# Experts' stage: a later weight request, VectorE one unit ahead with the moments, and token parts of 6 and 10 units

## The diff under test

The two requests for the experts' weights move on ScalarE's queue from the start of the stage to behind unit 2. ScalarE copies the tokens of unit u+1 before it takes the square root of unit u, and VectorE takes the moments of unit u+1 before it finishes unit u (`mv` and `rstd` have two buffers). The parts have 6 and 10 units in place of 8 and 8, so 48 scatters come first and 80 are issued between additions; there are 55 and 87 tiles in place of 71 and 71. TensorE's walk over the units stays, but for the place of the first ranking. `ranks` shares PSUM with `xT_ps`, and `xT` and `hidden` share SBUF with the chunks of x.

```diff
-SEGMENTS = 2
-SEG_UNITS = 16 // SEGMENTS
+SEGMENT_UNITS = (6, 10)
...
-            act.dma_start(all_w[:, 0:E // 2], experts[:, 0:E // 2]).then_inc(weights, 16)
-            act.dma_start(all_w[:, E // 2:], experts[:, E // 2:]).then_inc(weights, 16)
...
-            for u in range(units):
+            def keep_tokens(u):
                 act.wait_ge(pe_t.sem, pe_t.upto(0, f"turned{u}"))
...
                 nc.scalar.copy(x_tok[u % 3][:], turned[u % 2][:]).then_inc(act_t.done(f"tok{u}"), 1)
+
+            def deviation(u):
                 act.wait_ge(dve_t.sem, dve_t.upto(0, f"eps{u}"))
-                nc.scalar.activation(rstd[:], rstd[:], ACT.Sqrt).then_inc(act_t.done(f"std{u}"), 1)
-                if u == SEG_UNITS - 1:
+                nc.scalar.activation(rstd[:, u % 2], rstd[:, u % 2], ACT.Sqrt).then_inc(act_t.done(f"std{u}"), 1)
+
+            keep_tokens(0)
+            for u in range(units):
+                if u + 1 < units:
+                    keep_tokens(u + 1)
+                deviation(u)
+                if u == 2:
+                    act.dma_start(all_w[:, 0:E // 2], experts[:, 0:E // 2]).then_inc(weights, 16)
+                    act.dma_start(all_w[:, E // 2:], experts[:, E // 2:]).then_inc(weights, 16)
+                if u == SEGMENT_UNITS[0] - 1:
                     exponent(0)
...
-            for u in range(SEG_UNITS):
-                unit(u)
-            route(0)
-            for u in range(SEG_UNITS, units):
-                unit(u)
+            moments(0)
+            for u in range(units):
+                if u + 1 < units:
+                    moments(u + 1)
+                finish(u)
+                if u == SEGMENT_UNITS[0] - 1:
+                    route(0)
             route(1)
```

More of the change, by code:

```diff
@@ L1 @@
+import itertools
 from contextlib import ExitStack
@@ L1556, in _ @@
             schedule(v, turn)
-SEGMENTS = 2
-SEG_UNITS = 16 // SEGMENTS
-SEG_BLOCKS = SEG_UNITS * 4
+SEGMENT_UNITS = (6, 10)
+SEGMENTS = len(SEGMENT_UNITS)
+UNIT_AT = (0,) + tuple(itertools.accumulate(SEGMENT_UNITS))
+SEG_BLOCKS = tuple(4 * n for n in SEGMENT_UNITS)
+MOST_BLOCKS = max(SEG_BLOCKS)
 SLOT_TILE = 128
-SEG_TILES = (SEG_BLOCKS * P * 2 + EXPERTS * (SLOT_TILE - 1)) // SLOT_TILE
-TILES = SEGMENTS * SEG_TILES
+SEG_TILES = tuple((n * P * 2 + EXPERTS * (SLOT_TILE - 1)) // SLOT_TILE for n in SEG_BLOCKS)
+TILE_AT = (0,) + tuple(itertools.accumulate(SEG_TILES))
+TILES = TILE_AT[-1]
 WIDTH = 256
@@ L1574, in ffn_phase @@
 def ffn_phase(nc, x_dram, out_dram, slots, cleared, experts, gate_w, gate_b, ones_mean, ones, before, identity, ramp, restart, names):
-    E, H, B4, NB, M = EXPERTS, HALVES, 4, SEG_BLOCKS, 4
+    E, H, B4, NB, M = EXPERTS, HALVES, 4, MOST_BLOCKS, 4
     units = UNITS
@@ L1588, in ffn_phase @@
         all_w = sb("all_w", [P, E, EXPERT_ROW])
-        first_rows = sb("first_rows", [P, NB * ROW])
-        rows = [first_rows[:].rearrange("p (b w) -> p b w", w=ROW), sb("rows", [P, NB, ROW])[:]]
+        first_rows = sb("first_rows", [P, max(SEG_BLOCKS[0] * ROW, 3 * EXPERT_ROW)])
+        rows = [first_rows[:, 0:SEG_BLOCKS[0] * ROW].rearrange("p (b w) -> p b w", w=ROW), sb("rows", [P, SEG_BLOCKS[1], ROW])[:]]
         w_buf = [first_rows[:, i * EXPERT_ROW:(i + 1) * EXPERT_ROW] for i in range(3)]
@@ L1596, in ffn_phase @@
         mean_sb, ones_sb, before_sb, ident = (sb(n, [P, P]) for n in ("mean", "ones", "before", "ident"))
-        ramp_sb = sb("ramp", [P, SEG_TILES])
+        ramp_sb = sb("ramp", [P, max(SEG_TILES)])
         restart_sb, steps_sb = sb("restart", [P, NB * E]), sb("steps", [P, NB * E])
-        names_sb = sb("names", [P, SEGMENTS, NB], I32)
+        names_sb = sb("names", [P, BATCH * TOKENS // P], I32)
         stats = sb("stats", [P, B4, 6])
-        mv = sb("mv", [P, B4, 2])
-        rstd = sb("rstd", [P, B4])
-        prob = [sb(f"prob{s}", [P, NB, E]) for s in range(SEGMENTS)]
+        mv = sb("mv", [P, 2, B4, 2])
+        rstd = sb("rstd", [P, 2, B4])
+        prob = [sb(f"prob{s}", [P, SEG_BLOCKS[s], E]) for s in range(SEGMENTS)]
         top, total = sb("top", [P, NB]), sb("total", [P, NB])
@@ L1610, in ffn_phase @@
         low, high = sb("low", [P, NB]), sb("high", [P, NB])
-        index = [sb(f"index{s}", [P, 2, NB], I32) for s in range(SEGMENTS)]
-        passed = sb("passed", [P, SEG_TILES, E])
+        of_block, of_block_expert, of_expert_block = (top, total, low, high), (eq, count, first, rest, chosen, slot), (per_block, upto_block)
+        index = [sb(f"index{s}", [P, 2, SEG_BLOCKS[s]], I32) for s in range(SEGMENTS)]
+        passed = sb("passed", [P, max(SEG_TILES), E])
         filled = sem("filled")
-        of_tile = sb("of_tile", [P, SEG_TILES])
+        of_tile = sb("of_tile", [P, max(SEG_TILES)])
         owner = sb("owner", [P, TILES], I32)
         xt = [sb(f"xt{i}", [P, ROW]) for i in range(5)]
-        xT = [sb(f"xT{i}", [P, H, P]) for i in range(2)]
-        hidden = [sb(f"hidden{i}", [P, M, P]) for i in range(2)]
+        xT = [x_ch[1][:, i, 0:H * P].rearrange("p (k n) -> p k n", n=P) for i in range(2)]
+        hidden = [x_ch[0][:, i].rearrange("p (m n) -> p m n", n=P) for i in range(2)]
         biased = sb("biased", [P, WIDTH])
@@ L1624, in ffn_phase @@
         router = psum("router", [P, 512])
-        ranks = psum("ranks", [P, 2, NB * E])
         xT_ps = [psum(f"xT_ps{i}", [P, 512]) for i in range(2)]
+        ranks = xT_ps
         hid_ps = [turned[0][:].rearrange("p b w -> p (b w)")[:, i * 512:(i + 1) * 512].rearrange("p (m n) -> p m n", n=P) for i in range(2)]
@@ L1636, in ffn_phase @@
         pe_y = Track(ctx, nc, "ffn_pe_y", tile_steps("y"))
-        act_t = Track(ctx, nc, "ffn_act", unit_steps("tok", "std"))
+        act_t = Track(ctx, nc, "ffn_act", [f"tok{u}" if n == "tok" else f"std{u - 1}" for u in range(units + 1) for n in ("tok", "std")
+                                            if (n == "tok" and u < units) or (n == "std" and u)])
         act_route = Track(ctx, nc, "ffn_act_route", [f"exp{s}" for s in range(SEGMENTS)])
@@ L1640, in ffn_phase @@
         act_hid = Track(ctx, nc, "ffn_act_hid", [f"gelu{i}_{m}" for i in range(TILES) for m in range(M)])
-        dve_t = Track(ctx, nc, "ffn_dve", ["gw_mean", "gw_c"] + unit_steps(
-            *[f"stats{j}_" for j in range(B4)], *[f"mv{j}_" for j in range(B4)], "eps", "rstd",
-            *[f"norm{j}_" for j in range(B4)], *[f"logit{j}_" for j in range(B4)]))
+        moments_steps = lambda u: [f"stats{j}_{u}" for j in range(B4)] + [f"mv{j}_{u}" for j in range(B4)] + [f"eps{u}"]
+        finish_steps = lambda u: [f"rstd{u}"] + [f"norm{j}_{u}" for j in range(B4)] + [f"logit{j}_{u}" for j in range(B4)]
+        dve_t = Track(ctx, nc, "ffn_dve", ["gw_mean", "gw_c"] + moments_steps(0) + [
+            n for u in range(units) for n in (moments_steps(u + 1) if u + 1 < units else []) + finish_steps(u)])
         dve_route = Track(ctx, nc, "ffn_dve_route", [f"{n}{s}" for s in range(SEGMENTS) for n in (
@@ L1675, in _ @@
             for i in range(TILES):
-                if i % SEG_TILES == 0:
-                    sp.wait_ge(dealt[i // SEG_TILES], 16 * 2 * NB)
+                if i in TILE_AT:
+                    s = TILE_AT.index(i)
+                    sp.wait_ge(dealt[s], 16 * 2 * SEG_BLOCKS[s])
                 if i >= 5:
@@ L1684, in _, with dealt_by @@
             pool.wait_ge(cleared, 16)
+            def dealt_by(i):
+                return min(2 * SEG_BLOCKS[1], i * 2)
             for s in range(SEGMENTS):
                 pool.wait_ge(dve_route.sem, dve_route.upto(0, f"index_high{s}"))
-                pool.wait_ge(dve_t.sem, dve_t.upto(0, f"norm3_{(s + 1) * SEG_UNITS - 1}"))
+                pool.wait_ge(dve_t.sem, dve_t.upto(0, f"norm3_{UNIT_AT[s + 1] - 1}"))
                 if s == 0:
-                    for blk in range(NB):
+                    for blk in range(SEG_BLOCKS[0]):
                         for c in range(2):
@@ L1693, in _ @@
             for i in range(TILES):
[L1694 to L1697, removed]
+                for k in range(dealt_by(i), dealt_by(i + 1)):
+                    blk, c = k // 2, k % 2
+                    pool.indirect_dma_start(slots, bass.IndirectOffsetOnAxis(index[1][:, c, blk:blk + 1], 0),
+                                            rows[1][:, blk], None).then_inc(dealt[1], 16)
                 if i == 0:
@@ L1733, in rank @@
                 pe.wait_ge(dve_route.sem, dve_route.upto(0, f"chosen{s}"))
-                picked = chosen[:].rearrange("p b e -> p (b e)")
-                nc.tensor.matmul(ranks[:, 0], before_sb[:], picked, start=True, stop=True)
-                nc.tensor.matmul(ranks[:, 1], ones_sb[:], picked, start=True, stop=True).then_inc(pe_route.done(f"ranks{s}"), 1)
+                n = SEG_BLOCKS[s] * E
+                picked = chosen[:].rearrange("p b e -> p (b e)")[:, 0:n]
+                nc.tensor.matmul(ranks[0][:, 0:n], before_sb[:], picked, start=True, stop=True)
```

(119 more changed lines are left out.)

## The computation

```python
def _ln_t(v, eps=1e-5):
    m = jnp.mean(v, axis=-1, keepdims=True)
    s = jnp.var(v, axis=-1, keepdims=True)
    return (v - m) / jnp.sqrt(s + eps)

def _L1_ffn_ref(x, gate_w, gate_b, W1, b1, W2, b2):
    ...
    logits = xf @ gate_w + gate_b
    probs = jax.nn.softmax(logits, axis=-1)
    top2_vals, top2_idx = jax.lax.top_k(probs, 2)
    cw = jnp.zeros((N, Ee), dtype=xf.dtype).at[jnp.arange(N)[:, None], top2_idx].add(top2_vals)
    def step(acc, params):
        w1, bb1, w2, bb2, we = params
        h = jax.nn.gelu(xf @ w1 + bb1, approximate=False)
        y = h @ w2 + bb2
        return (acc + we[:, None] * y, None)
    ...
t = t + _L1_ffn_ref(_ln_t(t), ...)
```

## Baseline

| | before |
|---|---|
| median of three runs | 4137.47 us |
| the profiled execution's own time | 4135.84 us |
| its span in the profile | 4133.8 us |
| PE busy | 3305.9 us (80%) |
| DVE busy | 2532.7 us (61%) |
| ACT busy | 1739.2 us (42%) |
| POOL busy | 1845.0 us (45%) |
| additions to the output, L1704 | 142, 240.9 us of POOL |

### Its profile

The page is one execution under the profiler, slowest core; times in us unless marked ns, Lnnn a source line. Parts: engine busy times, 40 slices in busy tenths (PEclk is TensorE's granted clock), DMA queues, the critical chain, the costliest instruction groups (busy, mean ns, idle before and its releaser), DMA issues. The chain is left out here.

```text
span 4133.8 us, 110095 instructions
## 1 busy us (share of the span) xinstructions
PE 3305.9 (80%) x44204; PEld 2598.6 (63%) x44204; DVE 2532.7 (61%) x4215; ACT 1739.2 (42%) x2820; POOL 1845.0 (45%) x810
## 2 busy tenths in 40 slices
PE   3669999994749999998388787888888556788887
PEld 1259999993329999997144444444444446677776
DVE  4257667675247676675178767777778464454554
ACT  0456666662256666664233333233332112233332
POOL 1047667673017676764133333333333057733333
PEclk9779999997859999999588888888988559999999
DMA  3134444445214444446920000000000444433333
GB/s 139 55 72 102 104 104 102 95 101 161 101 41 94 101 104 102 101 91 168 211 58 17 17 32 17 32 17 17 32 17 22 173 167 94 93 57 56 58 59 48
DMA packets 136493, 334.30 MB, mean 81 GB/s; under 512 B 26160, under 2 KB 92080, under 8 KB 118320
## 3 DMA queue, kind: packets, MB, share of 16 engines
q1 hardware_dynamic: 86304, 245.52, 23.4%
q0 software_dynamic: 31200, 52.78, 6.2%
q10 hardware_dynamic: 18480, 28.75, 2.9%
HBM read 187.12 MB, written 89.91 MB: 67 GB/s over the span
## 5 line engine op out<-in xcount | busy, mean ns | idle before, releaser
L570 POOL TENSOR_SCALAR sa_hy<-sa_hy 128x2048 f32<-128x2048 f32 x66 | 502.4, 7612 | 385.1 <-ACT sa_hy L670 385.1
L1076 POOL TENSOR_TENSOR at_pair<-at_q,at_v 128x1024 f32<-128x1024 f32 (+15 forms) x256 | 355.6, 1392 | 708.1 <-PE at_paired L1246 708.0
L600 PE MATMUL sa_out<-sa_A,cl_v_table 128*128 128x128 f32 x4224 | 526.8, 281 | 2.7 <-DVE sa_A L774 2.7
L600 PEld LDWEIGHTS sa_out<-sa_A,cl_v_table 128*128 128x128 f32 x4224 | 489.8, 193 | 16.4 <-DVE sa_A L774 3.1
L647 PE MATMUL sa_pairs<-sa_hx_own,sa_ahy 128*64 128x128 f32 x8192 | 497.8, 274 | 0.0
L774 DVE COPY sa_A<-sa_pairs 128x1024 f32<-128x1024 f32 x256 | 313.6, 1225 | 264.0 <-PE sa_pairs L647 264.0
L647 PEld LDWEIGHTS sa_pairs<-sa_hx_own,sa_ahy 128*64 128x64 f32 x8192 | 443.2, 137 | 0.0
L1704 POOL DMA_INDIRECT out<-ffn_res,ffn_xt x142 | 240.9, 1697 | 367.6 <-DMA out<-ffn_res,ffn_xt 296.3
L658 ACT COPY sa_scores<-sa_singles 128x512 f32<-128x512 f32 x528 | 281.3, 586 | 213.8 <-PE sa_singles L594 213.8
L567 POOL TENSOR_TENSOR sa_hx<-sa_ramp,cl_where 128x2048 f32<-128x2048 f32 x66 | 239.0, 3621 | 251.2 <-DMA sa_minus_y<-in_minus_y 187.6
L619 PE MATMUL sa_singles<-sa_scores,sa_hy_t 128*64 128x64 f32 x8192 | 288.2, 228 | 28.6 <-issue 17.6
(11 more groups left out here) (305 smaller groups left out, 5817.5 us busy)
## 6 DMA issues: line engine op xcount, KB each, us to landing
sa_wy<-rows_y SPq DMA_DIRECT2D x136, 512.0 KB, 6.4
sa_hx_own<-sa_hx SPq DMA_DIRECT2D x264, 256.0 KB, 4.5
slots<-in_c_empty ACTq DMA_DIRECT2D x1, 18815.0 KB, 107.8
ffn_xt<-slots SPq DMA_DIRECT2D x142, 132.5 KB, 2.1
ffn_all_w<-in_f_experts ACTq DMA_DIRECT2D x2, 4632.0 KB, 19.1
gn_x<-in_x_in SPq DMA_DIRECT2D x4, 2048.0 KB, 14.9
fe_x<-in_x_in SPq DMA_DIRECT2D x16, 512.0 KB, 3.5
base<-fe_base POOLq DMA_DIRECT2D x16, 512.0 KB, 2.9
```

The costliest lines, as they stand in the source:

```text
L570: return nc.gpsimd.tensor_scalar(buf, buf, 1.0, 1.0, ALU.min, ALU.subtract)
L600: mm = nc.tensor.matmul(out_ps[:, 0:P], v_table[:, x], A[:, x], start=(x == 0), stop=(x == HS - 1), skip_group_check=True)
L1076: nc.gpsimd.tensor_tensor(dst, q_part, v_part, ALU.mult).then_inc(pool_b.done(f"pair{i}"), 1)
```

## Forecast, written ahead of the run

It took one loop per unit through transposes, copy, moments, normalizing and router to bound the walk. First addition 33 us later, plus 5 us for eight more interleaved tiles, in all 38 to 40 us: 4177 us, 4158 to 4196.

## Measured

The changed kernel takes 4175.19 us (median of five runs, 4171.75 to 4186.88), against 4136.76 us for the kernel before in the same comparison. The ratio is 1.01, 95% interval 1.0086 to 1.0115. The profiled execution took 4173.55 us.

What follows compares the result with a forecast made beforehand.

Steps and rivals of the forecast that it cites:

- The loop: Walk over the units: transposes, copy, moments, normalizing and router form one loop per unit, 10.7 us a unit against 5.47.
- The start: Start of the walk: weights requested later leave the constants' path; first transposes near 3255 in place of 3272.6, gaining 17 us.
- The delayed chunk of x: Walk over the units: the sixth chunk of x queues behind the weights, giving back 4 us.
- The second routing and the first addition: After the walk: second routing starts at 3434, about 21 us long, ends at 3455; first addition at 3466, 33 us later.
- The parts of 6 and 10: Additions: tiles with interleaved scatters take 5.40 us, later ones 4.81; eight more interleaved tiles add 5 us.
- The other side: Walk: the look-ahead does not close the loop, units stay at 5.47 us, kernel about 4098 us; chance of faster 0.06.

## Afterwards

### Why the prediction was right

The prediction was 4177 us (4158 to 4196), slower; measured were 4175.19 us, against 4136.76 before. The main cause is the one it named: with VectorE one unit ahead and one buffer for the router's product, a unit of the walk takes 10.57 us in place of 5.47 (10.94 for two). With the look-ahead undone and all else of the change kept, the kernel took 4105.8 us; with the look-ahead alone put into the kernel before, it took 4181.6 us where that kernel took 4129.5.

That the figure fell within 2 us is in part luck. In the profiles, counted from the request of the last constant, the first addition came 35.9 us later than before, where 33 were forecast, and the rest took 7.0 us more, where 5 were; the stage itself began 5.1 us earlier in this profile, which hid the difference.

- **The loop.** The prediction read that TensorE may not write unit u's router product before the logits of unit u-1 are read, and that VectorE now takes the moments of unit u before those logits. The moments of u need the transposes of u, and TensorE's queue does these only after the router of u-1. So a chain that used to cover two units covers one. It sized the loop from the old chain as 10.94 us less the wait for the square root, 10.7; measured were 10.57: from the start of VectorE's `mv` to that of the normalizing, with the square root between, it was 1.07 us and is 0.70. Before the router TensorE now waits 5.19 us in almost every unit. With a second PSUM bank for the router and the same order on VectorE the wait is 0.18 us or nothing, but for 6.70 us once behind the first routing, and the kernel took 4114.43 us. The Trainium skill, Perfetto Trace Analysis, section Matmuls, says that independent groups of matmuls should rotate through PSUM banks, so that reading one out overlaps the next group; that run agrees, its first addition coming 61 us earlier than with one bank.
- **The start.** It said that the constants would land without the weights ahead of them, a gain of 17 us. From the last constant's request to the first transposes it was 23.74 us before and 4.47 after, a gain of 19.3. The absolute start, 3255 us, was missed by 7: 5 of these are that the whole stage began earlier in this profile.
- **The delayed chunk of x.** It put 4 us on the sixth chunk of x queueing behind the weights; TensorE waited 8.24, so the term was half of what it should have been. The chunk, requested 1 us behind the second half of the weights, landed 26.02 us later, 2 us after them. With the weights requested at the start this wait goes, but the first addition comes 10.5 us later and the kernel takes 4188.79 us: the later request is worth about 10 us.
- **The second routing and the first addition.** It put the start of the second routing at 3434, its length at 21 us and the first addition at 3466; measured were 3429.89, 20.6 us and 3463.37. Counted from the constants' request, the second routing ends 59 us later than before (206.7 against 147.8). The first addition now follows it by 12.9 us in place of 36.0, since the first scatters, which before ended 20 us behind the second routing and so set the first addition, are done 53 us ahead of its end, as it said.
- **The parts of 6 and 10.** It added 5 us for eight more tiles with scatters between them. In the changed kernel an interleaved tile took (3676.75 - 3463.37)/39 = 5.47 us, a later one (4171.6 - 3676.75)/103 = 4.80, which again gives about 5. A direct comparison does not show it: the kernel before with the look-ahead alone, and the change with the weights requested at the start, differ by the parts and the buffers shared to make room for them, and both profiles have 230.2 us to the first addition and 706.8 behind it (medians 4181.6 and 4188.79 us). So with the loop closed the parts gain nothing either: the walk is then so slow that the first scatters end ahead of the second routing even with parts of 8 and 8, by 10 us. Their gain shows with the look-ahead undone: the second routing ends 147.5 us behind the constants' request, as before the change (147.8), but the first scatters are all issued 14.5 us ahead of that end, and the first addition follows it by 12.0 us in place of 36.0. The later weights gain almost nothing there (19 us at the start, 18.37 lost at the sixth chunk).
- **The other side.** Its rival was a walk at 5.47 us a unit and 4098 us, 39 us faster. With the loop opened the walk is that fast, but the kernel took 4105.8 us without the look-ahead and 4114.43 with two banks, 24 and 15 us faster than the 4129.5 of the kernel before beside them. The sixth chunk, which then waits 18 to 19 us in place of the 4 that were put on it, can account for 14 or 15 us of what is missing; no run shows this apart.

Not shown is what two router banks would give in the old order, what the parts of 6 and 10 would give alone, and what a still later or split weight request would give; none was tried.

### What to carry to other kernels

Before an engine is moved one step ahead, follow the loop once through all engines: what it now does first may need work that another engine queues behind a wait for what it does second. If the loop closes through a single buffer, give that buffer a second copy first. With it the look-ahead did no harm here, and no good either: the kernel took 4114.43 us with the look-ahead and two banks, 4105.8 without the look-ahead, since TensorE's own work already filled 10.4 of the 10.95 us that two units took. A bulk load moved off a start should be placed where no small load needed soon is requested behind it.

### What the runs showed of the hardware

In these traces a small transfer requested behind a large one on another queue landed with the large one. The last constants, 32 KB, took 22.7 us behind the two halves of the weights (4632 KB each) and 2.0 us without them; a 512 KB chunk of x took 26.02 us behind them and 3.95 us without. Before the change a constant of only 4 KB, requested at 3245.11 between the two halves, took 13.8 us, and the first half, requested at 3245.03, took 13.7. The landings of the last constants in the DMA view of the two kernels, before and then after (KB, us):

```profile
ffn_names<-in_c_names SPq DMA_DIRECT2D x1, 32.0 KB, 22.7
```

```profile
ffn_names<-in_c_names SPq DMA_DIRECT2D x1, 32.0 KB, 2.0
```

The Trainium skill, DMA: Bandwidth & Descriptors, section Queues, rings and completion order, says that a DMA engine takes turns between queues by packets, and that a transfer's semaphore is written only after every earlier write of that engine, across its queues. The second half fits both cases here: before the change the second half of the weights landed 24.5 us after its issue at 3245.44 and the last constants 1.6 us later; in the changed kernel it landed 24.9 us after 3276.75 and the chunk of x 2.2 us later. No run here tells the turns from the order of the writes.
